# A transformer block on one core: the second half of attention moved two positions forward in every body

### What does this kernel compute?

```python
mod = (silu(c) @ wmod).reshape(8, 6, 1, -1)       # sa, ca, ga, sb, cb, gb
h = layernorm(x) * (1 + ca) + sa
scores = einsum('bqhd,bkhd->bhqk', h @ w_q.T, h @ w_k.T) * scale
out = einsum('bhqk,bkhd->bqhd', softmax(scores), h @ w_v.T)
x = x + ga * (out.reshape(B, S, D) @ w_o.T)
h = layernorm(x) * (1 + cb) + sb
top 2 of softmax(h @ gate_w.T) + gate_b  ->  cw
g, l = the even and odd columns of (h @ w1 + b1) * (h @ w3 + b3), per expert
y = (min(g, 7) * sigmoid(1.702 * g) * (clip(l, -7, 7) + 1)) @ w2 + b2
x = x + gb * (sum(cw * y) + shared(h))
```

### What does the change do?

Transposed scores and exponentials of head i + 2 stand in position i (`LEAD = 2`); the first two heads of a sequence are made in positions 14 and 15 of the body before. The attention groups move from positions 5, 9, 13 and 0 of the next body to 3, 7, 11 and 14, and the one behind the last body goes. `maxima_lo` of the first half moves from position 11 to 10. In the set-up, the statistics of tokens past the first four tiles and the table load of the exponential stand earlier in body -1, the normalisation of sequence 2 moves from body 0 into body -1, and for the first sequence the high half `hh` is written before `hf`, and the first product waits for `hh` at its start and for `hl` ahead of its third matmul.

```diff
--- before.py
+++ after.py
@@ -49,21 +49,20 @@
 
     QK_AT, QKB_AT = (5, 8, 11, 14), (5, 8, 11, 14)
     HI_AT, STACK_AT = (5, 8, 11, 14), (6, 9, 12, 15)
-    ATTENDB_AT, FOURTHB_AT = (5, 9, 13), 0
+    LEAD = 2
     XNT_AT, H_AT, HL_AT = 2, 3, 3
     V_AT, V_OUT_AT = 10, 11
-    ATTEND_AT, ATTEND_OUT_AT = (5, 9, 13), (5, 10, 14)
-    FOURTH_AT, FOURTH_OUT_AT = 0, 1
+    ATTEND_AT, ATTEND_OUT_AT = (3, 7, 11, 14), (3, 8, 12, 15)
     MAXT1_AT, PARTS1_AT = 0, 1
-    MAXT0_AT, PARTS0_AT = 9, 11
+    MAXT0_AT, PARTS0_AT = 9, 10
     MAXT00_AT, MHI00_AT, PARTS00_AT = 8, 9, 9
     OT_AT, DIV_AT = (5, 7), (4, 8)
     CT_AT, CT_OUT_AT = 13, 13
     QK1_AT, HI1_AT, STACK1_AT = (7, 9, 11, 13), (7, 10, 11, 13), (8, 10, 12, 14)
     XNT1_AT, H1_AT, HL1_AT = 0, 2, 5
-    VAR1_AT, STD_AT, RSTD_AT = 10, 12, 14
+    VAR1_AT, STD_AT, RSTD_AT, XN_TWO_AT = 7, 8, 10, 13
     MODR_AT, MODR_OUT_AT, MOD1_AT, GUARD_AT = 4, 5, 6, 6
-    EXP_TABLE_AT = 13
+    EXP_TABLE_AT = 12
     MHI0_AT, MHI1_AT = 9, 0
 
     VARA_AT = 3
@@ -605,10 +604,9 @@
                 if at(b, 0):
                     act.wait_ge(mod_done, 2)
                 src = half_bank
-                act.activation(hf[par][:], src, ACT.Identity, bias=mod[:, 0, bass.ds(b, 1)],
-                             scale=mod1[:, 1, bass.ds(b, 1)]).then_inc(h_ready, 1)
-                act.activation(hh[par][:], src, ACT.Identity, bias=mod[:, 0, bass.ds(b, 1)],
-                             scale=mod1[:, 1, bass.ds(b, 1)]).then_inc(h_ready, 1)
+                for out in (hh, hf) if at(b, 0) else (hf, hh):
+                    act.activation(out[par][:], src, ACT.Identity, bias=mod[:, 0, bass.ds(b, 1)],
+                                 scale=mod1[:, 1, bass.ds(b, 1)]).then_inc(h_ready, 1)
 
             def hi_part(b, n):
 
@@ -691,20 +689,20 @@
             def body(b, par):
                 last = isinstance(b, int) and b == NB - 1
                 for i in range(SLOTS):
-                    if i == 0 and has(b, 2) and not early(b):
+                    if i == 0 and has(b, 2) and not early(b) and not at(b, 0):
                         normalise(b + 2)
                     if i == 11 and isinstance(b, int) and b == -2:
                         normalise(1)
-                    if has(b, 0):
-                        exps(b, i)
+                    if has(b, 0) and i + LEAD < SLOTS:
+                        exps(b, i + LEAD)
+                    if has(b, 1) and i + LEAD >= SLOTS:
+                        exps(b + 1, i + LEAD - SLOTS)
                     if i == MHI1_AT and has(b, 0):
                         maxima_hi(b, 1)
                     if i == (MHI00_AT if early(b) else MHI0_AT) and has(b, 1):
                         maxima_hi(b + 1, 0)
                     if last and i == GEXP_AT:
                         gate_exp(0)
-                    if i == FOURTH_OUT_AT and has(b, -1):
-                        attended(b - 1, 1 - par, G - 1)
                     if i == (H1_AT if early(b) else H_AT) and has(b, 2):
                         normed(b + 2, par)
                     if i in (HI1_AT if early(b) else HI_AT) and has(b, 2):
@@ -719,6 +717,8 @@
                         act.wait_ge(mod_mm, 2)
                         act.activation(mod[:, 2:6, :], bank[T_BANK][:, 0:4 * NB].rearrange("p (a b) -> p a b", a=4),
                                        ACT.Identity).then_inc(mod_rest, 1)
+                    if early(b) and i == XN_TWO_AT:
+                        normalise(2)
                     if early(b) and i == EXP_TABLE_AT:
                         act.activation(sigc[:, 0:1], zcol[:], ACT.Exp)
                     if i == CT_OUT_AT and has(b, -1):
@@ -734,7 +734,6 @@
                         act.activation(std1[:, FIRST:NT], std1[:, FIRST:NT], ACT.Sqrt).then_inc(std_done, 1)
 
             bodies(act, body)
-            attended(NB - 1, (NB - 1) % 2, G - 1)
             act.wait_ge(w13lo, NX)
             act.wait_ge(small_in, 6 * DMA)
             act.wait_ge(gb_ready, 1)
@@ -1167,10 +1166,12 @@
 
         @block.tensor
         def _(pe):
-            def product(out, hi, lo, rhi, rlo):
+            def product(out, hi, lo, rhi, rlo, low_half=None):
 
                 pe.matmul(out, hi, rhi, start=True, stop=False)
                 pe.matmul(out, lo, rhi, start=False, stop=False)
+                if low_half is not None:
+                    pe.wait_ge(hl_ready, low_half)
                 return pe.matmul(out, hi, rlo, start=False, stop=True)
 
             pe.wait_ge(silu_done, 1)
@@ -1200,7 +1201,11 @@
 
             def qk_step(b, par, n, k):
 
-                pe.wait_ge(hl_ready, b + 1)
+                first = at(b, 0) and n == 0 and k == 0
+                if first:
+                    pe.wait_ge(h_ready, 1)
+                else:
+                    pe.wait_ge(hl_ready, b + 1)
                 if k == 0 and not (isinstance(b, int) and b < 2):
                     pe.wait_ge(stage_ready, 4 * b + n)
                 if k == 0 and at(b, 1) and n >= 2:
@@ -1209,7 +1214,8 @@
                 g = 2 * half + k
                 wh = wrep[0][:, qk, J * g:J * g + J].rearrange("p h c d -> p (h c d)")
                 wl = wrep[1][:, qk, J * g:J * g + J].rearrange("p h c d -> p (h c d)")
-                last = product(a_bank(b, n)[:, k * S:(k + 1) * S], wh, wl, hh[par][:], hl[par][:])
+                last = product(a_bank(b, n)[:, k * S:(k + 1) * S], wh, wl, hh[par][:], hl[par][:],
+                               1 if first else None)
                 if k == 1:
                     last.then_inc(qk_mm, 1)
 
@@ -1366,12 +1372,10 @@
                 for i in range(SLOTS):
                     if has(b, 1):
                         scores_q(b + 1, 1 - par, i)
-                    if has(b, 0):
-                        scores_k(b, par, i)
-                    if i == FOURTH_AT and has(b, -1):
-                        attend(b - 1, 1 - par, G - 1, 0)
-                    if i == FOURTHB_AT and has(b, -1):
-                        attend(b - 1, 1 - par, G - 1, 1)
+                    if has(b, 0) and i + LEAD < SLOTS:
+                        scores_k(b, par, i + LEAD)
+                    if has(b, 1) and i + LEAD >= SLOTS:
+                        scores_k(b + 1, 1 - par, i + LEAD - SLOTS)
                     if i == MAXT1_AT and has(b, 0):
                         maximaT(b, par, 1)
                     if i == 3 and isinstance(b, int) and b == -2:
@@ -1388,8 +1392,7 @@
                         modulation_rest()
                     if i in ATTEND_AT and has(b, 0):
                         attend(b, par, ATTEND_AT.index(i), 0)
-                    if i in ATTENDB_AT and has(b, 0):
-                        attend(b, par, ATTENDB_AT.index(i), 1)
+                        attend(b, par, ATTEND_AT.index(i), 1)
                     if i == CT_AT and has(b, -1):
                         concatT(b - 1)
                     if i == OUT_AT and has(b, -1):
@@ -1405,8 +1408,6 @@
                             gate(t)
 
             bodies(pe, body)
-            attend(NB - 1, (NB - 1) % 2, G - 1, 0)
-            attend(NB - 1, (NB - 1) % 2, G - 1, 1)
 
             def first_layer(c, n):
```

### Where does the old version spend its time?

How to read it: one execution, slowest core, us unless ns; L and a number is a source line. 1 busy time by engine, 2 the same in 40 slices (tenths; PEclk the granted TensorE clock), 3 DMA queues, 4 the chain that set the end, 5 groups by cost and what they waited for, 6 DMA issues and landing times.

```text
span 337.7 us, 6312 instructions
## 1 busy us (share of the span) xinstructions
PE 307.0 (91%) x1884; PEld 222.8 (66%) x1884; DVE 284.0 (84%) x563; ACT 215.2 (64%) x403; POOL 206.5 (61%) x295
## 2 busy tenths in 40 slices
PE   1786998989999999989999999999999997999983
PEld 1655775867777776766776867766767664776751
DVE  6789787888888888888827799999789999999994
ACT  4635878787878888776765745555475842555451
POOL 2175557474756757478691377648975753766681
PEclk9969999999999999999999999999999997999999
DMA  6820000200000000000000422111223111231110
GB/s 174 292 98 3 5 4 3 66 2 4 4 2 5 2 2 2 1 4 3 3 3 0 105 72 78 34 62 62 62 67 89 44 56 57 58 75 62 67 59 31
DMA packets 9579, 15.39 MB, mean 46 GB/s; under 512 B 3112, under 2 KB 3888, under 8 KB 9424
## 3 DMA queue, kind: packets, MB, share of 16 engines
q1 hardware_dynamic: 9408, 14.80, 14.5%
q10 hardware_dynamic: 144, 0.26, 0.3%
HBM read 13.67 MB, written 1.12 MB: 44 GB/s over the span
## 4 chain that ended last, share of the span: by engine, by line
PE 44%; DVE 29%; issue 11%; POOL 8%; ACT 4%; DMA 1%; SPq 1%; DVEq 0%; ACTq 0%; POOLq 0%
PE bank L1266 8%; PE bank L1238 7%; PE bank L1172 5%; DVE M L886 5%; PE bank L1250 5%; PE bank L1174 5%; PE bank L1173 5%; DVE F L1090 4%; DVE F L1138 4%; DVE F L1098 4%; PE bank L1449 3%; POOL F L543 2%; POOL F L552 2%; DVE F L1101 2%; DVE F L1093 2%
## 5 line engine op out<-in xcount | busy, mean ns | idle before, releaser
L886 DVE TENSOR_REDUCE M<-bank 128x2 f32<-128x512 f32 x128 | 85.8, 683 | 19.9 <-PE bank L1238 19.1
L635 ACT ACTIVATE F<-bank 128x512 f32<-128x512 f32 x128 | 73.6, 598 | 10.5 <-PE bank L1250 8.8
L552 POOL TENSOR_TENSOR F<-F 128x512 f32<-128x512 f32 x35 | 46.2, 1321 | 54.2 <-DVE F L1138 40.7
L1238 PE MATMUL bank<-Kx,Qst 128*128 128x512 f32 x128 | 59.7, 469 | 6.9 <-DVE M L886 6.4
L751 ACT ACTIVATE F<-bank,b 128x512 f32<-128x512 f32 x36 | 24.8, 689 | 53.1 <-PE bank L1174 53.1
L1250 PE MATMUL bank<-Qst,Kx 128*128 128x256 f32 x256 | 51.8, 285 | 0.0
L1250 PEld LDWEIGHTS bank<-Qst,Kx 128*128 128x128 f32 x256 | 46.9, 189 | 5.7 <-ACT F L635 0.6
L543 POOL TENSOR_TENSOR F<-F,cwB 128x512 f32<-128x512 f32 x32 | 47.1, 1471 | 0.4 <-DVE F L1093 0.4
L462 POOL TENSOR_SCALAR Kx<-stage,cols 128x256 fp32r<-128x256 f32 x96 | 45.0, 486 | 0.0
L459 POOL TENSOR_TENSOR Qst<-stage,zcol 128x256 fp32r<-128x256 f32 x24 | 14.7, 611 | 44.5 <-DVE stage L869 44.5
L1449 PE MATMUL bank<-F,w 128*128 128x512 f32 x72 | 38.1, 613 | 2.7 <-POOL F L552 2.5
(11 more groups left out here) (147 smaller groups left out, 624.6 us busy)
## 6 DMA issues: line engine op xcount, KB each, us to landing
cwB<-cw_scratch SPq DMA_DIRECT2D x32, 256.0 KB, 3.1
F<-in_w SPq DMA_DIRECT2D x1, 2304.0 KB, 11.3
Qst<-mhl SPq DMA_DIRECT2D x64, 4.0 KB
xs<-in_x SPq DMA_DIRECT2D x3, 256.0 KB, 4.9
out_y<-ga_b SPq DMA_DIRECT2D x3, 256.0 KB, 3.4
w<-in_w SPq DMA_DIRECT2D x1, 576.0 KB, 12.2
ga_b<-ga_scratch SPq DMA_DIRECT2D x1, 512.0 KB, 4.8
xs<-in_x ACTq DMA_DIRECT2D x1, 256.0 KB, 3.9
```

The source lines that it names most:

```text
L552: pool.tensor_tensor(av[r], X[r], sg[r], ALU.mult).then_inc(a_ready, 1)
L635: act.activation(pt[i % PE_RING], bank[ST_BANK + i % 2][:], ACT.Exp, scale=SCALE)\
L886: dve.tensor_reduce(out=M[:, par, i % 2, 2 * (i // 2):2 * (i // 2) + 2], in_=bank[S_BANK + i % 2][:].rearrange("p (a k) -> p a k", a=2), a ...
L1238: pe.matmul(bank[S_BANK + i % 2][:], Qst[par][:, g, qt * P:(qt + 1) * P], Kx[:, par, 2 * pair:2 * pair + 2, :].rearrange("p a b -> p (a b) ...
```

### How long did it take before?

| what | value |
|---|---|
| median of 3 runs | 339.8 us (339.66 to 340.01) |
| the profiled execution | 339.47 us, span 337.7 us |
| TensorE busy | 307.0 us (91% of the span) |
| VectorE busy | 284.0 us (84%) |
| ScalarE busy | 215.2 us (64%) |
| GpSimd busy | 206.5 us (61%) |
| chain that ended last | TensorE 44%, VectorE 29%, issue 11%, GpSimd 8% |
| row maxima on VectorE, L886 | 128 of 683 ns |
| exponentials on ScalarE, L635 | 128 of 598 ns |

### Faster or slower?

New time over old: 1.0134, so slower.

The changed kernel takes 344.62 us (median of 4 runs, 344.27 to 344.98), the kernel before beside it 339.9 us. The ratio is 1.0134 (95% interval 1.0113 to 1.0154): slower by 4.7 us.

A forecast was written before the change was run, and what follows sets the result against it. TensorE was taken to bound the middle of the attention part, so gains could come only from the ends or waits: 339.8 - 0.4 (first product) - 0.4 (end) - 0.9 (fourth group's waits) = 338.1 us, range 335.3 to 341.2.

The forecast's parts named there:

- The step that failed: Fourth group in position 14, behind six products, needn't wait 0.26 us for its exponential: up to 1.8 us, half counted.
- The term that was named and made too small: Dense positions 11 and 14 may starve VectorE, so only half of up to 1.8 us over seven bodies was counted.
- The way to a slower kernel: Position 14: rows of the maxima come late, margin 0.4 us; missed by 0.4 us in seven bodies, 341.8 us; slower 0.20.
- The fill: Ahead of body 0: about 2 us of added matmuls, with room on TensorE (busy 14.85 of 18 us), taken as even.
- the first product: In the set-up: the first product starts on the high half and brings about 0.4 us.
- The end: Behind the gate's matmuls TensorE has 2 us less, but VectorE's routing lets only about 0.4 us through.

### Why was the prediction wrong?

The main cause of the measured outcome is the fourth attention group's move from position 0 of the next body to position 14. With that group put back at position 0 (and a group made to wait until the one before it is copied out), and all the rest of the change kept, the kernel took 337.35 us in place of 344.62; a steady body (the mean of bodies 2 to 5) fell from 20.03 to 18.85 us, and TensorE's waits for the row maxima, between 71 and 147 us, from 5.3 to 0.8 us. TensorE's idle time fell from 1.34 to 0.25 us a body. The prediction had 338.1 us for the whole change.

- **The step that failed**: the prediction said that the fourth group "needn't wait" any more in position 14 and counted 0.9 us as saved over seven bodies. The wait for the exponential went (0.26 us a body), but a body grew by 0.92 us. The prediction priced the group by what it waits for itself, and not by what it covers. In position 0 its 1.07 us stood amid the stretch in which VectorE does the stacking, the residual, the low half of the maxima and the statistics (2.45 us beside three maxima in three positions). There TensorE had work while VectorE was behind. After the change TensorE ran out of it and waited 1.12 us ahead of the scores of position 2.
- **The term that was named and made too small**: the prediction warned that two dense positions, 11 and 14, may starve VectorE, and took off half of the gain for it. In position 14 six projection products and the group stood together, and VectorE sat idle 1.30 us (0.47 before), just ahead of its heaviest stretch. In position 11 the same pair made it idle 1.22 us, and that cost nothing to be seen: it was still there in the kernel with the fourth group back, whose body is the shortest. With the group one position later, at 15, the body took 19.55 us in place of 20.03; the idle 1.30 us were gone, but the residual then waited up to 0.7 us for the output projection behind the group.
- **How the two share the loss**: the group's move costs 1.18 us a body. In the kernel before with the set-up part alone and the group moved from position 0 to 3, where no projection stands, a body took 19.76 us against 19.11 with it at 0, and the kernel 341.04 against 338.13 us. So a position 0 without the group costs about 0.65 us a body by itself, of which a part (1.3 us in four bodies) is a wait for ScalarE that this place brings. By the difference 0.5 us a body are left for the place right behind six projection products, or up to 0.9 if the wait for ScalarE is taken out of the 0.65. That rest was not isolated: the kernel with the last projection moved from position 14 to 13 took 349.49 us through a new wait for the stacking ahead of it.
- **The way to a slower kernel was the wrong one**: late rows of the maxima were named. They made TensorE wait once, 0.9 us; those that position 14 needs had landed by 86.5 us, ahead of their use at 86.85. With the lead of two positions kept and all four groups in their old places the kernel took 336.81 us.
- **The fill**: it was taken as even, with 0.4 us from the first product. Position 0 of body 0 came 1.3 us earlier, and the set-up part alone was worth 2.0 us (338.13 against 340.12 us). The sum missed it on the good side. The 1.3 us are of one profile each, and this mark moves between executions: with the same set-up and the fourth group back it stood at 33.08 us, where it is 32.21 after the change and 33.55 before; the mean granted clock from 22 to 34 us was 0.80 there, 0.89 after the change and 0.85 before. How much the first product gave by itself was not measured.
- **The end**: the forecast was that the routing on VectorE lets only about 0.4 us through. From the last gates to the first expert product passed 7.05 us, where it was 7.55, and VectorE's idle 0.43 us in front of that product are gone. This step was right up to there; from the gates to the end of the span only 0.2 us remain of it.

Put together from the marks of the two timelines: -1.3 us in the fill and -0.3 by body 2, +3.7 in bodies 2 to 5, +1.7 in body 6, +1.4 up to the gates, -0.5 in the routing and +0.3 behind it make, within rounding, the +4.9 us of the span.

### What carries over to other kernels?

When a block of work is moved, ask not only what it waits for but which wait of another engine it covers where it stands: list, position by position, each engine's extra work, and keep the bound engine's large blocks where its partner is busiest. In this kernel TensorE was 96% busy in the steady part and was still held by VectorE, as a pair of banks stands between the two: 2.45 us of side work on VectorE in positions 15 to 1 came back as a wait of 1.12 us on TensorE ahead of position 2. Idle time of the partner is not the measure by itself: 1.22 us of it in position 11 cost nothing to be seen. A change of several parts is worth undoing part by part: here the place of one group hid a gain of 2.8 us in the rest (337.35 against 340.12 us).

### What did the runs show of the hardware?

Scores that follow an attention group come late. The weight loads of the kernel after (start, us):

```profile
88.02 0.59 PEld L1272 LDWEIGHTS bank<-F,Vb 128*32 128x32 f32 x16
89.02 0.19 PEld L1244 LDWEIGHTS bank<-Kx,Qst 128*128 128x128 f32 x1 [0.41 <-issue]
```

The load for the scores begins at 89.02, together with their matmul and 0.31 us after the start of the group's last one (88.71). From the start of the last matmul ahead of the scores to the matmul behind them pass 0.65 us where a group stands ahead, and 0.34 to 0.36 us behind transposed scores, projections or transpositions of the maxima (medians from 40 to 170 us). Where a transposition of the maxima follows the group, as in positions 0 and 9 of the kernel before, the group costs less: from its last matmul to the first matmul behind the two transpositions pass 0.45 us, and 0.25 us where transposed scores stand ahead of the same two (kernel after). The section "Step-by-step: what each phase is for" of the Trainium skill's page "TensorE: Matmul & The Clock Gate" describes the load of the stationary operand as an instruction of its own ahead of the matmul; the lines agree, with 0.19 us for one.

After the change scores follow each of the four groups of a body; before, they followed one, and transpositions the other three. By the steps above that is an estimated 0.3 us of the 0.4 us by which TensorE's busy time rose in a body; no run isolated it. With the lead kept and all groups in their old places, and so with the old followers, busy time was already 0.17 us a body above that of the kernel before (18.44 against 18.27), so a part of the rise has another source. The rise is not what made the kernel slower: with the fourth group back, busy time was 18.59 us a body, and the body was the shortest.
